# Transposed q in two halves and a new order of work at the hand-over between batches of attention

## The edit

- The second transpose of q is made in two halves: heads 0 to 7 into bank 5 (`qmT`), heads 8 to 15 into bank 6 (`qmU`), the second after VectorE has emptied bank 6 (`qka`). ScalarE copies the first half (`qma`), VectorE the second (`qmb`); before, ScalarE copied all of it. The copies of transposed q and k are told by two semaphores, one for each engine.
- The first scores for the maxima of the next turn are issued at the end of a turn, and need VectorE's half of q and k only.
- The last quarter of the V product and the copy of its output move into the next turn, behind the first transposed scores (step 0).
- VectorE normalises the input rows of batch b+2 behind the first maximum, not ahead of it; the division moves from step 1 to 2, the merge from 3 to 4, the output projection from 5 to 6, and its addition from 5 to 6.
- The last routing step is cut in two: stage 4 keeps the addition that reads the bank and signals `posq`, on which TensorE now waits; stage 5 has the rest and comes in step 1 of a later turn.
- GpSimd copies v between the two pairs of row gathers, at the start of the turn that uses it, and not at the end of the turn before; ScalarE's `rows_out` and `high_rows` come in steps 2 and 3, not in 0 and 2.

```diff
--- before.py
+++ after.py
...
@@ -278,6 +278,10 @@
             elif b in (B - 2, B - 1):
                 c = B // 2 - 3 + b - (B - 2)
                 table = {0: (c, 0), 2: (c, 1), 4: (c, 2), 6: (c, 3), 11: (c, 4)}
+            if b % 2 == 0 and 6 <= b < B:
+                table[1] = ((b - 6) // 2, 5)
+            elif b == B - 1:
+                table[1] = (LAST - 4, 5)
...
@@ -542,20 +546,27 @@
                                                     in_=xr[:, kk, t, :].bitcast(I32), in_offset=None).then_inc(rt[f"sent{kk}"], 16)
 
                 def turn(b, par, has, pair):
-                    def rows():
+                    def rows(t):
                         if has(4):
                             wait(pool, "stats", b + 3)
-                            for t in range(2):
-                                for kk in range(TOPK):
-                                    pool.indirect_dma_start(out=yg[:, par, t, kk, :], out_offset=None, in_=y_rows,
-                                                            in_offset=Offset(ap=pos_u[:, 2 * (b + 4) + t, kk:kk + 1], axis=0)
-                                                            ).then_inc(yg_sem[par], 16)
+                            for kk in range(TOPK):
+                                pool.indirect_dma_start(out=yg[:, par, t, kk, :], out_offset=None, in_=y_rows,
+                                                        in_offset=Offset(ap=pos_u[:, 2 * (b + 4) + t, kk:kk + 1], axis=0)
+                                                        ).then_inc(yg_sem[par], 16)
 
                     def deviations():
                         if has(3) or has(-1):
                             deviate(b, par)
 
-                    rows()
+                    rows(0)
+                    if has(1):
+                        wait(pool, "PV", 4 * b)
+                        pool.wait_ge(at["vtmp"], 2 * (b + 2))
+                        v = v_tmp[:, :, :].rearrange("p t (h d) -> p t h d", d=DK)
+                        for odd in range(2):
+                            ins = pool.tensor_copy(v_ext[:, 1 - par, :, odd::2, odd * DK:(odd + 1) * DK], v[:, :, odd::2, :])
+                        ins.then_inc(at["vext"], 1)
+                    rows(1)
                     if has(-2):
                         low_rows(b - 2)
                     for m, i in enumerate(sent_in(b)):
@@ -564,13 +575,6 @@
                         send(i)
                     if len(sent_in(b)) < 2:
                         deviations()
-                    if has(2):
-                        wait(pool, "PV", 4 * (b + 1))
-                        pool.wait_ge(at["vtmp"], 2 * (b + 3))
-                        v = v_tmp[:, :, :].rearrange("p t (h d) -> p t h d", d=DK)
-                        for odd in range(2):
-                            ins = pool.tensor_copy(v_ext[:, par, :, odd::2, odd * DK:(odd + 1) * DK], v[:, :, odd::2, :])
-                        ins.then_inc(at["vext"], 1)
...
@@ -705,7 +709,7 @@
 
                 def turned(b, par):
                     pe.wait_ge(at["Oc"], b)
-                    wait(pe, "qkTc", 2 * (b + 2) if b + 1 < B else 2 * B)
+                    pe.wait_ge(at["qmb"], min(b + 1, B))
...
@@ -758,7 +762,7 @@
                     dst = place_bank(c)[:, 320:320 + E * t]
                     pe.wait_ge(rt["memb"], c + 1)
                     if c > 0:
-                        pe.wait_ge(rt["posc"], c)
+                        pe.wait_ge(rt["posq"], c)
...
@@ -768,12 +772,14 @@
                     for n in range(12):
                         if n == 0:
                             if maxima:
-                                pe.wait_ge(at["qkTc"], 2 * (b + 2))
-                                job_scores(b, par, 0, False, True)
+                                pe.wait_ge(at["qkb"], b + 2)
                                 job_scores(b, par, 1, False, True)
                             if scores:
-                                pe.wait_ge(at["qmTc"], b + 1)
+                                pe.wait_ge(at["qma"], b + 1)
+                                pe.wait_ge(at["qmb"], b + 1)
                                 job_scores(b, par, 0, True, False)
+                            if back:
+                                job_pv(b - 1, 1 - par, 3)
                         elif scores and n == 1:
                             job_scores(b, par, 1, True, False)
                         elif n > 1 and (scores or maxima):
@@ -784,20 +790,22 @@
                             turned(b, par)
                         if front and n == 1:
                             pe.wait_ge(at["xa"], b + 3)
-                            wait(pe, "qmTc", b + 1)
+                            wait(pe, "qma", b + 1)
                             for t in range(2):
                                 ins = pe.transpose(bank[5][:, t * P:(t + 1) * P], xa[:, t, :], ident[:, :])
                             ins.then_inc(at["xaT"], 1)
-                        if back and n == 3:
+                        if back and n == 4:
                             merged(b, front)
                         if front and n == 4:
                             pe.wait_ge(at["xaTc"], b + 3)
-                            wait(pe, "qkTc", 2 * (b + 2))
+                            wait(pe, "qka", b + 2)
+                            wait(pe, "qkb", b + 2)
+                            wait(pe, "qmb", b + 1)
                             wait(pe, "att", b)
                             for t in range(2):
                                 pe.matmul(bank[6 + t][:, 0:3 * D], xaT[:, t * P:(t + 1) * P], w_qkv[:, :],
                                           start=True, stop=True).then_inc(at["qkv"], 1)
-                        if back and n == 5:
+                        if back and n == 6:
                             projected(b)
                         if has(-2) and n == 7:
                             rows_turned(b - 2)
@@ -823,17 +831,22 @@
                         if b >= 2:
                             pe.wait_ge(rt["lgc"], b - 1)
                         if 11 in todo:
-                            pe.wait_ge(rt["posc"], todo[11][0] + 1)
-                        for t in range(2):
-                            for g in range(G):
-                                ins = pe.transpose(h16(5)[:, g * L + t * P:g * L + (t + 1) * P],
-                                                   q_s[:, 1 - par, t, 4 * g:4 * g + 4, :].rearrange("p h w -> p (h w)"),
-                                                   ident_h[:, :])
-                        ins.then_inc(at["qmT"], 1)
-                    if scores:
-                        job_pv(b, par, 3)
+                            pe.wait_ge(rt["posq"], todo[11][0] + 1)
+                        for half, name in ((0, "qmT"), (1, "qmU")):
+                            if half:
+                                wait(pe, "qka", b + 3 if front else B)
+                            for t in range(2):
+                                for g in range(2):
+                                    ins = pe.transpose(h16(5 + half)[:, g * L + t * P:g * L + (t + 1) * P],
+                                                       q_s[:, 1 - par, t, 8 * half + 4 * g:8 * half + 4 * g + 4, :]
+                                                       .rearrange("p h w -> p (h w)"), ident_h[:, :])
+                            ins.then_inc(at[name], 1)
+                    if front:
+                        pe.wait_ge(at["qka"], b + 3)
+                        job_scores(b + 1, 1 - par, 0, False, True)
 
                 sequences(turn)
+                job_pv(B - 1, (B - 1) % 2, 3)
...
@@ -1014,6 +1027,11 @@
                     wait(act, "wo", b - 1)
                     act.activation(attT[:, :], bank[5][:, 0:L], ACT.Copy).then_inc(at["attTc"], 1)
 
+                def outputs_back(b, par):
+                    act.wait_ge(at["PV"], 4 * b + 4)
+                    wait(act, "OT", b - 1)
+                    act.activation(o_sb[:, par, :, :].rearrange("p r s -> p (r s)"), bank[4][:, :], ACT.Copy).then_inc(at["Oc"], 1)
+
                 def turn(b, par, has, pair):
                     scores, maxima, front, back = has(0), has(1), has(2), has(-1)
                     todo = steps_of(b)
@@ -1027,11 +1045,13 @@
                             act.wait_ge(at["xaT"], b + 3)
                             wait(act, "qkv", 2 * (b + 2))
                             act.activation(xaT[:, :], bank[5][:, 0:L], ACT.Copy).then_inc(at["xaTc"], 1)
-                        if back and n == 3:
+                        if back and n == 0:
+                            outputs_back(b - 1, 1 - par)
+                        if back and n == 4:
                             merged_back(b)
-                        if has(-2) and n == 0:
+                        if has(-2) and n == 2:
                             rows_out(b - 2)
-                        if has(-2) and n == 2:
+                        if has(-2) and n == 3:
                             high_rows(b - 2)
```

(60 more changed lines are left out.)

## The computation

```python
x = x + 0.5 * ffn(layernorm(x))     # x: (16, 256, 128) float32
x = x + attn(layernorm(x))
x = x + 0.5 * ffn(layernorm(x))

def attn(x):                        # 16 heads of 8, 256 positions
    q, k, v = (split_heads(x @ W.T) for W in (Wq, Wk, Wv))
    q, k = rope(q), rope(k)
    scores = where(causal, q @ k.T / sqrt(8), -1e9)
    return (softmax(scores) @ v).merge_heads() @ Wo.T

def ffn(x):                         # 8 experts, the best 2 of each token
    S = sigmoid(x @ Wg)
    G, I = top_k(S, 2)
    y = gelu(x @ W1[e] + b1[e]) @ W2[e] + b2[e]     # for every expert e
    return sum_e(combine(G, I)[e] * y[e])
```

## The kernel as it stood

| what | before |
|---|---|
| time, median of 3 runs (lowest to highest) | 793.28 us (792.04 to 798.17) |
| profiled execution: time, span | 801.51 us, 799.7 us |
| mean granted TensorE clock of the profiled execution | 0.908 |
| busy share of the span: PE, DVE, ACT, POOL | 74%, 76%, 49%, 56% |
| chain that ended last, by engine: PE, DVE, issue, ACT | 51%, 30%, 7%, 4% |
| row maxima, `L1204 DVE TENSOR_REDUCE` x192 | 131.8 us busy, 694 ns each; 37.9 us idle before them, of it 19.9 us until `PE bank L680` |
| exponentials, `L1025 ACT ACTIVATE` x192 | 113.9 us busy, 594 ns each; 57.5 us idle before them |
| a copy of 128x512 f16 from PSUM, `L1600 DVE COPY` x78 | 424 ns each |

### Profiler output for the unedited kernel

How to read it: one execution, slowest core, us unless ns; L and a number is a source line. 1 busy time by engine, 2 the same in 40 slices (tenths; PEclk the granted TensorE clock), 3 DMA queues, 4 the chain that set the end, 5 groups by cost and what they waited for, 6 DMA issues and landing times.

```text
span 799.7 us, 20301 instructions
## 1 busy us (share of the span) xinstructions
PE 593.4 (74%) x6573; PEld 407.0 (51%) x6606; DVE 608.4 (76%) x1552; ACT 391.4 (49%) x877; POOL 446.6 (56%) x619
## 2 busy tenths in 40 slices
PE   0411299999952799999898989899892299999930
PEld 0401278888851334554444444444441188888820
DVE  6999558878843758888889898988636389999925
ACT  1540044445421146666666666667542056666620
POOL 6473677777607524444465656544565247777742
PEclk9999999999985569999999999999955589999985
DMA  8070023333511000000011111100111323233228
GB/s 251 1 210 0 18 64 83 83 82 90 75 37 37 17 11 15 21 22 22 21 35 35 34 35 35 34 22 21 35 38 44 108 61 86 81 86 84 66 76 273
DMA packets 54323, 48.97 MB, mean 61 GB/s; under 512 B 7536, under 2 KB 45456, under 8 KB 54224
## 3 DMA queue, kind: packets, MB, share of 16 engines
q1 hardware_dynamic: 45136, 28.98, 12.7%
q0 software_dynamic: 9088, 18.70, 8.9%
HBM read 25.81 MB, written 19.74 MB: 57 GB/s over the span
## 4 chain that ended last, share of the span: by engine, by line
PE 51%; DVE 30%; issue 7%; ACT 4%; DMA 3%; POOL 2%; SPq 1%; DVEq 0%; POOLq 0%; ACTq 0%
PE bank L942 6%; DVE q_s L1204 5%; PE bank L941 5%; PE bank L927 5%; PE bank L929 4%; PE bank L928 4%; PE bank L943 4%; DVE slab L1549 3%; PE bank L916 2%; PE bank L674 2%; PE bank L698 2%; DVE rot L1399 2%; PE bank L798 2%; DVE stage L1395 2%; DVE stats L1229 2%
## 5 line engine op out<-in xcount | busy, mean ns | idle before, releaser
L1122 ACT ACTIVATE hid<-bank,b_c 128x256 f32<-128x256 f32 x312 | 122.2, 474 | 131.9 <-PE bank L929 131.0
L1204 DVE TENSOR_REDUCE q_s<-bank 128x2 f16<-128x512 f32 (+1 forms) x192 | 131.8, 694 | 37.9 <-PE bank L680 19.9
L1025 ACT ACTIVATE hid<-bank 128x512 f32<-128x512 f32 x192 | 113.9, 594 | 57.5 <-PE bank L671 31.6
L941 PE MATMUL bank<-w_hl,hid_hl 128*128 x624 | 124.1, 224 | 8.7 <-DVE ys L1616 7.9
L602 POOL DMA_INDIRECT y_table<-ys,slab x78 | 92.5, 1186 | 56.1 <-ACT ys L1131 44.2
L942 PE MATMUL bank<-w_hl,hid_hl 128*128 x624 | 122.0, 224 | 0.3
L943 PE MATMUL bank<-w_hl,hid_hl 128*128 x624 | 120.7, 222 | 0.0
L596 POOL DMA_INDIRECT xs<-xn_table,idx x78 | 95.9, 1230 | 29.4 <-issue 14.6
L1609 DVE TENSOR_TENSOR hid_hl<-hid,hid_hl 128x1024 f16<-128x1024 f32 x78 | 95.5, 1225 | 2.7
L927 PE MATMUL bank<-xT,w_hl 128*128 128x256 f16 x312 | 88.6, 284 | 5.0 <-DVE xT L1600 4.9
L928 PE MATMUL bank<-xT,w_hl 128*128 128x256 f16 x312 | 88.6, 284 | 0.0
(11 more groups left out here) (276 smaller groups left out, 1408.2 us busy)
## 6 DMA issues: line engine op xcount, KB each, us to landing
xs<-region SPq DMA_DIRECT2D x39, 130.0 KB, 2.2
y_table<-ys SPq DMA_DIRECT2D x39, 128.0 KB, 1.8
w_hl<-y_table SPq DMA_DIRECT2D x16, 256.0 KB, 5.3
x<-in_L_attn_x SPq DMA_DIRECT2D x4, 512.0 KB, 6.5
stage<-in_L_ffn_W SPq DMA_DIRECT2D x2, 1024.0 KB, 7.0
xn_table<-slab SPq DMA_DIRECT2D x4, 512.0 KB, 6.0
slab<-slab SPq DMA_DIRECT2D x16, 128.0 KB
out<-x SPq DMA_DIRECT2D x8, 256.0 KB, 5.5
```

Of the source, the lines that this page charges most:

```text
L941: pe.matmul(dst, hh[0], w[0], start=(ft == 0), stop=False)
L1025: act.activation(pr[:, j % 2, part, :], bank[2 + n % 2][:, :], ACT.Exp, scale=SC).then_inc(at["exp"], 1)
L1122: ins = act.activation(hid[:, u, ft, :], bank[2 * u + ft // 2][:, (ft % 2) * TILE:(ft % 2 + 1) * TILE], ACT.Gelu_apprx_tanh, bias=b1_c[:, ...
L1204: dve.tensor_reduce(dst, bank[n % 2][:, :].rearrange("p (g k) -> p g k", g=ng), AX.X, ALU.max, negate=True).then_inc(at["max"], 1)
```

## A guess before measuring

VectorE was taken as the bound. Even-to-odd hand-overs lose about 1.0 us; odd-to-even ones lose 1.0 and some 0.3, regaining 1.15; seven pairs at about 0.9 to 1.2 make 6 to 8 us: 799.5 us, range 782 to 811.

## Measured

Change in run time: +0.89%.

The kernel after takes 804.35 us (median of 4 runs, 803.31 to 805.81), the kernel before 795.72 us (792.04 to 800.44, the three runs of the table above and one more). The ratio is 1.0089, with a 95% interval of 1.005 to 1.0129: slower by 0.9%. Even the first division of attention starts at times from 298.21 to 306.84 us in the traces of this study. That is why most of what follows counts single turns instead, in stretches in which the granted clock is 1.00.

The account below looks back on a forecast made before the run.

Parts of the forecast that it names:

- TensorE needs as long to the third scores as before: From transposed q, TensorE still does the V product before those scores, plus 0.3 to 0.5 us for new copies.
- An earlier first maximum: At the hand-over, VectorE's first maximum starts without the 0.86 us V product ahead of it.
- The moved division: VectorE's division, 1.01 us, goes from ahead of the third maximum to behind it, without slack: 1.0 us lost per hand-over.
- That VectorE sets the pace: Inside a batch of attention VectorE was taken as the bound, busy 35.30 of 40.00 us.
- Seven pairs of turns: Seven pairs of an even-to-odd and an odd-to-even hand-over, each losing about 0.9 to 1.2 us, 6 to 8 us together.
- The routing split: TensorE's wait for the last routing step, 1.15 us before each odd-to-even hand-over, 6.9 us in six places, mostly goes.
- VectorE's extra copy of half of q: VectorE takes over half of the q copy from ScalarE, about 0.42 us by a copy of that shape.
- The rest: TensorE's wait for VectorE's q copy and the later output copy, 0.3 to 0.5 us; some 0.3 counted at odd-to-even hand-overs.
- The strongest rival: Third scores come early enough to hide the moved division: about 781 us; no own chance, faster by over 1% had 0.25.

## Looking back

### Why the prediction was right, and where its steps missed

The prediction was a loss of 6 to 8 us, 799.5 us with a range of 782 to 811, from a division that is moved to where VectorE has no slack. The kernel became slower by 0.9% (ratio 1.0089, interval 1.005 to 1.0129), at 804.35 us. The largest of its chances, 0.40, stood on a loss of over 1%; the measured ratio lies just under that line, and its interval on both sides of it.

The main cause of the loss is the place of the division. With the division back ahead of the third maximum, and the moved half of the routing step ahead of it, twelve turns of attention at full granted clock take 237.65 us; they take 243.75 in the changed kernel and 235.69 in the old one. That is 6.1 of the 8.06 us lost. With the division and its followers moved alone, in the otherwise old kernel, the time was 1.0103 times that of before (1.0012 to 1.0193).

Step by step:

- **TensorE needs as long to the third scores as before and some 0.3 to 0.5 us for new waits, so VectorE's idle time only moves.** Right. From the transposes of q to the end of the third scores TensorE took 5.62 us where it took 5.11. Between 300 and 575 us VectorE's wait before the first maximum (15.4 us in all) and that before the division (9.5 us) are gone, and the waits for scores before later maxima, the third of a turn above all, grew from 4.3 to 24.7 us. An earlier first maximum, which the change brought, gained nothing by itself: VectorE ran ahead and met the same queue of TensorE's work two maxima later.
- **The moved division costs about 1.0 us a turn.** About right in turns with routing, two of which keep VectorE busy for 35.4 of 41.2 us: moving it alone in the old kernel cost 0.9 us a turn (40.0 to 41.82 us for two), and moving it back in the changed kernel, behind the routing half, gave 0.7 (41.20 to 39.76). Wrong as a price for every turn. In turns without routing the old kernel with the division moved takes 19.20 us against 19.10, and the changed kernel takes 19.58 us wherever it divides. That VectorE sets the pace does not hold there: in the old kernel it is busy for only 16.0 of those 19.1 us (TensorE for 17.65), and a division has room.
- **Seven pairs of turns at 0.9 to 1.2 us.** The price of a pair was about right, the number was not: between the first and the thirteenth division there are four such pairs (three lost 1.1 to 1.2 us, the first 1.8), a single turn that lost 1.1 us, and three turns without routing that lost 0.5 to 0.7 us each, which the sum did not have. The two errors nearly cancelled, so that 6 to 8 us came so near to the 8.06 us measured is in part luck.
- **The routing split gives 1.15 us back at every odd-to-even hand-over.** Too large in size, and true only for where the half step then stands. With the split alone in the old kernel the odd-to-even turn fell by 0.89 us (20.67 to 19.78), but the even-to-odd one rose by 0.95 us, as VectorE did the half step behind the division, in a full stretch; two turns took 40.05 us against 40.0. The half step is free only where it stands ahead of what VectorE waits for, as it does in the changed kernel: its odd-to-even turn grew by 0.10 us only (20.67 to 20.77). With the division in step 1, putting the half step ahead of it and not behind it was worth 0.44 us in two turns (40.20 to 39.76).
- **VectorE's extra copy of half of q, 0.42 us a turn.** The time is right (425 ns), and the sum rightly did not count it as VectorE's cost: it stands in a stretch in which VectorE would wait for TensorE's scores. With ScalarE copying both halves, VectorE was busy for 0.8 us less in two turns with routing, and they took 41.51 us and not 41.20. What TensorE's wait for the copy costs was left out of the sum, and that run does not tell it.
- **The rest, put at 0.3 to 0.5 us a turn.** Of the right size, but the sum counted it in the odd-to-even turns alone. A turn without routing lost 0.48 us, about what TensorE's way to the third scores grew by (5.10 to 5.62 us there too). In that way stand two new waits of TensorE, 0.18 us for the copy of the output of the V product and 0.19 us for VectorE's copy of q and k. Putting the V product and its output copy back at the end of the turn gave back 0.14 us; the other wait no run removed, so its share is read from the trace alone.

The strongest rival, that the division would be hidden and the kernel come out at 781 us, failed at the point that it needed: the third scores came no earlier after the transposes of q, but 0.5 us later.

### What to carry to other kernels

When two engines take turns in bounding a loop, a wait of one of them is a slot: look at which work stands in it and what comes behind. Moving work from ahead of such a wait to behind it can cost nearly its full length (here 0.7 to 0.9 of 1.0 us a turn) if the engine is full behind it, and next to nothing if it has room there (0.1 us). Moving work out of a busy stretch pays only if it lands ahead of a wait. Read the idle time before each group of instructions before and after, and add it up: if a wait has only changed its place, nothing has been gained.

### What the runs showed of the hardware

A difference that the traces of this study show beside the turns themselves is TensorE's granted clock in a few stretches. Two windows of 5 us from the last turns of attention, of before and then of the kernel with the V product put back:

```profile
580.00:585.00 5.00, 5.00 (x33) 2.16 (x31) 2.38 (x11) 2.56 (x6) 2.05 (x3) 0.50 0.09 26
585.00:590.00 5.00, 5.00 (x31) 2.22 (x29) 1.66 (x8) 1.81 (x4) 3.72 (x11) 0.50 0.18 58
```

```profile
580.00:585.00 5.00, 4.96 (x46) 2.43 (x44) 2.43 (x15) 4.56 (x11) 2.46 (x4) 1.00 0.09 31
585.00:590.00 5.00, 4.74 (x58) 2.41 (x54) 1.62 (x8) 3.13 (x7) 3.98 (x7) 1.00 0.23 69
```

The first ran at the lower level (0.50, 1.2 GHz), the second at the higher (1.00, 2.4 GHz). Before and at the fall TensorE was less busy, 3.31 and 3.25 of 5 us from 570 to 580. But its busy time there does not tell the runs apart: in the second run it was 3.85 and 3.90 us, in the old kernel with the routing step cut in two 4.52 and 3.26 us, and in both the clock stayed at 1.00. The last two turns took 39.7 us in the first run and 32.1 in the second; in the profiled run of the changed kernel they took 38.7 us, at a mean clock of 0.7, and in that of the old kernel with the routing step cut in two 32.8 us, at 1.00. These are different kernels, so not all of it need be the clock's, but it is as much as the whole effect under study. The Trainium skill ("TensorE: Matmul & The Clock Gate", Part 1: The HAM clock gate) describes the lower clock as the default state, which activity releases; the rows agree in the two levels.

It also falls in the middle of attention: in the kernel with the division put back alone, one even-to-odd turn ran at a mean clock of 0.85 and took 22.05 us instead of 20.49.
